# A two-layer graph network: which engine fetches the source rows of a few tiles

## The edit

In layer 1, tiles 0 and 1 of the last of every 32 chunks are no longer gathered by GpSimd. SP fetches the one and ACT the other, with 128 one-row DMAs of 128 bytes each, in 32 pieces of four rows that are spread over 29 chunks (three of them have two pieces). The loops of all engines over the chunks of layer 1 become 32 chunks long, where they had four or eight. TensorE adds the fed chunk's rows with a matmul per tile in place of one for all four. In layer 2, SP and ACT now each fetch one tile of the same chunk of every 16, eight rows per chunk; ACT's own chunk in 32 goes. SP reads the window starts of four chunks at once, and loads the gather's indices at another chunk.

```diff
-    ACT_ROWS = 5
-    ACT_FED_AT = SUP - 1
+    LONG = 32
+    NLONG = (NCH - 2) // LONG
+    FED_P = 2
+    PIECE = 4
...
+        def feed(eng, f, lone, piece, landed):
+
+            _, at = nc.values_load_multi_w_load_instructions(
+                fed_ids[lone.half][0:1, f * P + piece * FED_ROWS:f * P + (piece + 1) * FED_ROWS], engines=(eng.engine,),
+                min_val=0, max_val=NPAD - 1, skip_runtime_bounds_check_because="a source node's number is below the number of nodes")
+            for k, row in enumerate(at):
+                p = piece * FED_ROWS + k
+                eng.dma_start(fed_rows[p:p + 1, lone.half, f, :], h_tab[ds(row, 1), :]).then_inc(landed[lone.half], 16)
+
+        def feed_step(eng, f, lead, u, lone, after, landed):
+
+            first = FED_AT - lead - SUP + 1
+            if u - first < SUP:
+                feed(eng, f, lone, u - first, landed)
+            elif after:
+                if u == first + SUP:
+                    eng.wait_ge(fed_ids_landed, 16 * after.ids_turn + 16)
+                    hold(eng)
+                feed(eng, f, after, u - first - SUP, landed)
...
+        def pieces_fed_at(at, first, last):
+
+            extra = [first + 7 * (k + 1) for k in range(P // PIECE - (last + 1 - first))]
+            if not at.feeds or not first <= at.i <= last:
+                return range(0)
+            n = at.i - first + sum(e < at.i for e in extra)
+            return range(n, n + 1 + (at.i in extra))
...
+        def feed_p(eng, f, piece, numbers):
+            for k, row in enumerate(numbers):
+                p = piece * PIECE + k
+                eng.dma_start(fed_p[p:p + 1, f, :], p_tab[ds(row, 1), :]).then_inc(fed_p_landed[f], 16)
...
 # SP, layer 1
+                    if at.i == 2 or s == 0:
+                        load_starts(c.quad, s)
+                    if s == 2 and at.i // SL + 1 < NQ:
+                        sp.wait_ge(prow_landed[0], 16 * TC * c.turn + 16 * TC)
+                        hold(sp)
+                        load_idx(c.quad + 1, 1 - at.i // SL % 2, idx_landed)
...
+                    for piece in pieces_fed_at(at, SL + 1, LONG + 1):
+                        feed_p(sp, 0, piece, p_row_numbers(sp, 0, piece))
...
 # GpSimd, layer 1 and layer 2
+                    gather(chunk_of(m, at), at.i // SL % 2, two, p_tab, prow, h1_summed, idx_landed, prow_landed,
+                           range(FED_P if at.fed else 0, TC))
...
-                gather(c, k, two, h_tab, rows, scattered, idx1_landed, rows_landed, range(u == FED_AT or act_fed(u, lone), TC))
+                gather(c, k, two, h_tab, rows, scattered, idx1_landed, rows_landed, range(2 if u == FED_AT else 0, TC))
...
# ACT, layer 1
+                pieces = pieces_fed_at(at, 3, LONG - 1) if at else []
...
+                numbers = [p_row_numbers(act, 1, piece) for piece in pieces]
                 if c:
                     relu_msg1(c)
+                for piece, rows_at in list(zip(pieces, numbers))[:1]:
+                    feed_p(act, 1, piece, rows_at)
                 if before:
                     relu_msg2(before)
                 if after2:
                     split_second(after2)
                 if after3:
                     split_first(after3)
+                for piece, rows_at in list(zip(pieces, numbers))[1:]:
+                    feed_p(act, 1, piece, rows_at)
...
# ACT, layer 2
-                at = lone.half * SUP + u
...
-                elif (at - 1) * ACT_ROWS < P:
-                    if at == 1:
-                        act.wait_ge(act_ids_landed, 16 * lone.act_turn + 16)
-                        hold(act)
-                    feed(at - 1)
+                feed_step(act, 1, 2, u, lone, after, act_row_landed)
...
# TensorE, layer 1
-                pe.wait_ge(prow_landed[s], 16 * TC * c.turn + 16 * TC)
-                pe.matmul(ps_h1[:, 0:P], prow[s][:, :, :].rearrange("p t o -> p (t o)"), ident[:, :], start=False, stop=True)\
-                  .then_inc(h1_summed[s], 1)
+                pe.wait_ge(prow_landed[s], 16 * at.tiles)
+                if at.fed:
+                    for f in range(FED_P):
+                        pe.wait_ge(fed_p_landed[f], 16 * P * at.turn + 16 * P)
+                        pe.matmul(ps_h1[f * H1:(f + 1) * H1, 0:P], fed_p[:, f, :], ident[:, :], start=False, stop=True)
+                    for t in range(FED_P, TC):
+                        ins = pe.matmul(ps_h1[t * H1:(t + 1) * H1, 0:P], prow[s][:, t, :], ident[:, :], start=False, stop=True)
+                else:
+                    ins = pe.matmul(ps_h1[:, 0:P], prow[s][:, :, :].rearrange("p t o -> p (t o)"), ident[:, :], start=False, stop=True)
+                ins.then_inc(h1_summed[s], 1)
```

More of the change, by code:

```diff
@@ L171, in gnn_two_layers @@
         qr_f = [sb(f"qr_f{s}", [3 * W, QR]) for s in range(SL)]
+        fed_p = sb("fed_p", [P, FED_P, H1])
+        fed_p_ids = [sb(f"fed_p_ids{f}", [1, P], i32) for f in range(FED_P)]
         qr_w = [sb(f"qr_w{s}", [3 * W, QR], bf16) for s in range(SL)]
@@ L177, in gnn_two_layers @@
         tile_sums = sb("tile_sums", [P, D])
[L178 to L181, removed]
+        fed_rows = h[2][:, 0:4, :].rearrange("p (k f) d -> p k f d", f=2)
+        fed_ids = [h[3].rearrange("p j d -> p (j d)")[0:1, 2 * k * P:2 * (k + 1) * P].bitcast(i32) for k in range(2)]
         bank = [ctx.enter_context(nc.psum_tensor(f"bank{k}", [P, 512], f32)) for k in range(8)]
@@ L225, in gnn_two_layers @@
         split_hi, split_lo = slot_sems("split_hi"), slot_sems("split_lo")
+        fed_p_ids_landed, fed_p_landed = slot_sems("fed_p_ids_landed", FED_P), slot_sems("fed_p_landed", FED_P)
         split_res, split_mid = sem("split_res"), sem("split_mid")
@@ L236, in gnn_two_layers @@
         pass1_ready, pass1_step = sem("pass1_ready"), sem("pass1_step")
-        fed_ids_landed, fed_row_landed = sem("fed_ids_landed"), slot_sems("fed_row_landed", 2)
-        act_ids_landed, act_row_landed = sem("act_ids_landed"), sem("act_row_landed")
+        fed_ids_landed = sem("fed_ids_landed")
+        sp_row_landed, act_row_landed = slot_sems("sp_row_landed", 2), slot_sems("act_row_landed", 2)
         block = ctx.enter_context(nc.Block())
@@ L344, in __init__ @@
             def __init__(self, m, two, half):
-                self.m, self.half, self.two = m, half, two
+                self.m, self.half = m, half
                 self.k = two * 2 + half
-                self.act_turn = m * (NSUP // 2) + two
                 self.turn = m * LONE_USES[half] + two
@@ L362, in superchunks @@
                 step(Chunk(m, quad, u % SL), u, quad % 2, m * (NQ // 2) + quad // 2, Lone(m, NSUP // 2, 0), None)
-        def act_fed(u, lone):
-            return u == ACT_FED_AT and lone.half == 1
         def tiles_gathered(c, u, lone):
-            if c.slot == ACT_FED_AT % SL:
-                return (c.m * (TC * SLOT_USES[c.slot] - NSUP // 2) + lone.two * (2 * TC * SUP // SL - 1)
-                        + (TC * ((lone.half * SUP + u) // SL + 1) - act_fed(u, lone)))
             if c.slot != FED_AT % SL:
@@ L373, in tiles_gathered @@
                 return TC * c.turn + TC
[L374 to L388, removed]
@@ L390, in pipelined @@
-        def pipelined(m_, eng, step):
[L393 to L404, removed]
+            return (c.m * (TC * SLOT_USES[c.slot] - 2 * (NSUP + 1)) + lone.k * (TC * SUP // SL - 2)
+                    + (TC * (u // SL + 1) - 2 * (u >= FED_AT)))
@@ new lines, in feed_step, with feed_first @@
+        def feed_step(eng, f, lead, u, lone, after, landed):
[7 more added lines that the diff above has]
+                feed(eng, f, after, u - first - SUP, landed)
+        def feed_first(eng, f, lead, m, landed):
+            eng.wait_ge(fed_ids_landed, 16 * Lone(m, 0, 0).ids_turn + 16)
+            hold(eng)
+            for piece in range(SUP - 1 - FED_AT + lead):
+                feed(eng, f, Lone(m, 0, 0), piece, landed)
@@ new lines, in gnn_two_layers, with __init__ @@
+        assert LONG % (2 * SL) == 0
+        class Long:
+            def __init__(self, m, long, i, tail=False):
+                self.i, self.long, self.turn = i, long, m * NLONG + long
+                self.feeds = 2 <= i and not tail
+                self.fed = self.feeds and i == LONG + 1
+                less = FED_P if i % SL == 1 else 0
+                fed_chunks = NLONG if tail else int(i >= LONG + 1)
+                self.tiles = (m * (TC * SLOT_USES[i % SL] - less * NLONG) + long * (TC * LONG // SL - less)
+                              + (TC * (i // SL + 1) - less * fed_chunks))
@@ new lines, in chunk_of, with longs, run @@
+        def chunk_of(m, at):
+            return Chunk(m, at.long * (LONG // SL) + at.i // SL, at.i % SL)
+        def longs(eng, m, step):
+            for i in range(2):
+                step(Long(m, 0, i))
+            with eng.Fori(0, NLONG) as long:
+                for i in range(2, LONG + 2):
+                    step(Long(m, long, i))
```

(104 more changed lines are left out.)

## What the kernel has to compute

```python
h = relu(layernorm(x))
# layer 1, per edge
src_f, dst_f = h[src], h[dst]
e = relu(concat([src_f, dst_f, edge_attr_64]) @ We1 + be1)        # 32 wide
e = relu(e @ We2 + be2)                                           # 128
e = relu(concat([dst_f, e]) @ Wn1 + bn1)                          # 64
e = relu(e @ Wn2 + bn2)                                           # 128
x = x + h + segment_sum(e, dst)
h = relu(layernorm(x))
# layer 2, per edge: a matrix for each of 8 edge types
msg = ((h @ W[etype])[src] + b[etype]) * edge_weight1
x = x + relu(segment_sum(msg, dst))
```

## The kernel as it stood

| | |
|---|---|
| median of 3 runs | 7930.05 us |
| the profiled execution, its time | 7925.78 us |
| its span in the trace | 7923.2 us |
| PE busy | 6824.3 us (86%) |
| DVE busy | 4298.0 us (54%) |
| ACT busy | 2360.7 us (30%) |
| GpSimd (POOL) busy | 5848.5 us (74%) |
| granted TensorE clock, 400 to 3,700 us (layer 1) | 1.00 |
| granted TensorE clock, 4,200 to 7,800 us (layer 2) | 0.88 |

### Profiler output for the unedited kernel

The page is one execution under the profiler, slowest core; times in us unless marked ns, Lnnn a source line. Parts: engine busy times, 40 slices in busy tenths (PEclk is TensorE's granted clock), DMA queues, the critical chain, the costliest instruction groups (busy, mean ns, idle before and its releaser), DMA issues. The chain is left out here.

```text
span 7923.2 us, 215368 instructions
## 1 busy us (share of the span) xinstructions
PE 6824.3 (86%) x52954; PEld 5277.4 (67%) x52954; DVE 4298.0 (54%) x15012; ACT 2360.7 (30%) x7307; POOL 5848.5 (74%) x6213
## 2 busy tenths in 40 slices
PE   7999999999999999999968887788878888778887
PEld 5666666666666666666656666666666666666666
DVE  5444444444444444444455555555555555555555
ACT  5444444444444444444430000000000000000000
POOL 4777777777777777777757777777777777777776
PEclk8999999999999999999988888988898888898888
DMA  5333333333333333333322222222222222222222
GB/s 140 87 86 87 87 86 87 87 86 87 87 86 87 87 86 87 87 86 87 87 84 56 56 56 56 56 56 56 56 56 56 56 56 56 56 56 56 56 56 78
DMA packets 630303, 585.31 MB, mean 74 GB/s; under 512 B 306227, under 2 KB 505147, under 8 KB 629228
## 3 DMA queue, kind: packets, MB, share of 16 engines
q1 hardware_dynamic: 422268, 325.27, 13.9%
q0 software_dynamic: 197856, 251.86, 13.8%
q10 hardware_dynamic: 9600, 1.60, 0.1%
HBM read 558.88 MB, written 19.27 MB: 73 GB/s over the span
## 5 line engine op out<-in xcount | busy, mean ns | idle before, releaser
L617 POOL DMA_INDIRECT shared<-p_tab,idx x3128 | 2951.7, 944 | 1041.6 <-issue 1039.8
L617 POOL DMA_INDIRECT rows_place<-h_tab,idx x3055 | 2882.4, 943 | 953.3 <-issue 833.8
L1209 PE MATMUL bank<-shared,rows_place 128*128 128x256 f32 x6110 | 1810.9, 447 | 611.2 <-DMA rows_place<-h_tab,idx 596.9
L1209 PEld LDWEIGHTS bank<-shared,rows_place 128*128 128x128 f32 x6110 | 1278.2, 219 | 874.5 <-DMA rows_place<-h_tab,idx 651.7
L1021 DVE SCALAR_TENSOR_TENSOR shared<-bank,key,late 128x256 f32<-128x256 f32 x3128 | 1291.3, 476 | 819.7 <-PE bank L1211 727.4
L775 ACT ACTIVATE h_place<-bank 128x256 f32<-128x256 f32 x782 | 299.6, 383 | 3474.6 <-PE bank L1211 3018.4
L1115 PE MATMUL bank<-h_sb,w_tile 128*128 128x128 f32 x6256 | 908.2, 288 | 70.0 <-DVE h_sb L932 0.9
L1115 PEld LDWEIGHTS bank<-h_sb,w_tile 128*128 128x128 f32 x6256 | 759.0, 191 | 280.0 <-DVE h_sb L932 280.0
L932 DVE TENSOR_SCALAR h_sb<-bank,be_col 128x128 f32<-128x128 f32 x782 | 274.2, 351 | 1236.0 <-PE bank L1108 1236.0
L1134 PE MATMUL bank<-wn_half,h_sb 128*128 128x128 f32 x6256 | 891.2, 286 | 0.0
L1222 PE MATMUL bank<-h_place,w_rel_sb 128*128 128x64 f32 x6256 | 860.6, 296 | 0.0
(11 more groups left out here) (94 smaller groups left out, 6333.4 us busy)
## 6 DMA issues: line engine op xcount, KB each, us to landing
rows_place<-in_dst_c SPq DMA_DIRECT2D x782, 192.0 KB
h_place<-h_tab SPq DMA_DIRECT2D x6272, 0.5 KB
shared<-in_edge_cols SPq DMA_DIRECT2D x782, 128.0 KB
shared<-p_tab,idx POOLq DMA_INDIRECT x3128
h_place<-h_tab ACTq DMA_DIRECT2D x3072, 0.5 KB
rows_place<-h_tab,idx POOLq DMA_INDIRECT x3055
qr_f<-qr_tab SPq DMA_DIRECT2D x782, 36.0 KB
idx<-in_src_t SPq DMA_DIRECT2D x393, 8.0 KB
```

Source lines behind the costliest of these rows:

```text
L617: pool.indirect_dma_start(out=rows_of[s][:, t, :], out_offset=None, in_=table, in_offset=bass.IndirectOffsetOnAxis(ap=idx[k][:, s * TC + t ...
L1209: pe.matmul(bank[s][:, 0:RW], there, hot_rel[s % 2][:, t, :], start=(t == 0), stop=(t == TC - 1))
```

## A guess before measuring

GpSimd's gathers were taken to set the time per chunk in both layers: 7,930 - 91 us for 73 gathers = 7,839, plus 8 us for late fed chunks, gives 7,847 us, range 7,832 to 7,890.

## Timing with the edit

Run time went up by 4.0%.

The changed kernel takes 8250.16 us (median of 8 runs, 8240.63 to 8255.11) against 7929.84 us of the kernel before (8 runs, 7927.6 to 7933.24): a ratio of 1.0402, 95% interval [1.0391, 1.0413]. It is 320 us slower, where 83 us of gain were forecast.

What follows compares the result with a forecast made beforehand.

Steps and rivals of the forecast that it cites:

- 73 gathers fewer are worth 73 x 1.248 = 91 us: GpSimd, both layers: 48 gathers go in layer 1 and 25 in layer 2, at 1.248 us each, 91 us saved.
- What may take some back is ACT: ACT's one-row DMAs: eight rows in layer 2 take about 4.6 us and some tenths, against GpSimd's 4.84 per chunk.
- ACT stands the added rows: ACT stays under GpSimd's 4.84 us per chunk in layer 2; layer 1's doubled pieces, about 1 us each, should be absorbed.
- hid between two activations as forecast: ACT in layer 1: four rows cost 1.54 us and fit into the 1.84 us between the starts of two ACTIVATEs.
- The 8 us that the forecast set aside for late fed chunks: Allowance of 8 us added to the forecast time for fed chunks that run late.
- The strongest way to the other side: ACT over 5 us per chunk paces layer 2, 125 us more there, layer 1 gains 60: about 7,990 us; slower 0.08.

## Afterwards

### Why the prediction was wrong

**Main cause.** In layer 1 of the changed kernel SP is the engine that sets the pace, and it is slower than GpSimd was. For each chunk it issues three large DMAs, and for 29 chunks in 32 it also reads four row numbers and issues four one-row DMAs: 4.8 to 5.4 us a step, 20.9 us for four chunks and 23.4 where one of them has eight rows (a doubled piece), against 20.0 for GpSimd's 16 gathers of 1.248 us each. Its waiting in 1,000 us of layer 1 fell from 339 to 27 us. With SP's rows alone taken back the kernel took 7866.69 us, with ACT's alone taken back 8244.41 us. With SP's row DMAs kept, but without the reading of their numbers (each group then fetches one row four times), it took 7834.41 us. So some 1.1 us of SP's step decides between 8,250 and 7,834 us: 0.8 us of reading numbers, and 0.26 us by which the four rows' issue is longer when each has a number of its own. How much the 0.8 us alone would have given wasn't tried.

**That 73 gathers fewer are worth 73 x 1.248 = 91 us.** Right as a price, and wrong as the forecast. Gathers set the time only as long as GpSimd is the slowest. Where SP had room, the sum held within 2 us: 91.9 us measured for 73 gathers (SP reads no row numbers), 59.7 for 49 (ACT alone feeds; 61.2 by the sum), and 31.6 for layer 2's 25 (no rows fetched in layer 1; 31.2 by the sum). The 7,834 us are close to this forecast's sum of 7,839, but they are another kernel's. In the changed kernel itself layer 2 gained 30 us, and layer 1 lost 351.

**"What may take some back is ACT."** This is the step that failed. The prediction priced the new work on ACT and had no term for the same work on SP, which in layer 1 already issued the three large loads of every chunk. SP's rows could have been read before the change: it issued for layer 1 in about two thirds of the time (339 us of waiting in 1,000), so it had 1.7 us of room in a chunk of 4.99 us. Four rows take 1.52 us to issue, behind a gap of some 1.0 us in which their numbers are read, 2.5 us in all. The reading of four window starts at once gave part of that back, but not enough: with SP's rows taken back, and the starts still read by four, SP waited 451 us in 1,000, which gives an estimate of 2.25 us of room per chunk (451 x 4.99 / 1,000), still under 2.5, and the doubled pieces come on top.

**That ACT stands the added rows.** Right. Five rows in 3.44 us, scaled to about 4.6 us for eight in layer 2, came out a little lower. ACT's timeline in layer 2 after the change:

```profile
5005.79 0.39 ACT L839 ACTIVATE h_place<-bank 128x256 f32<-128x256 f32 x1 [3.83 <-issue]
5006.76 3.03 ACTq L380 DMA_DIRECT2D h_place<-h_tab  x8
5010.00 0.38 ACT L839 ACTIVATE h_place<-bank 128x256 f32<-128x256 f32 x1 [3.76 <-issue]
5010.92 3.04 ACTq L380 DMA_DIRECT2D h_place<-h_tab  x8
5014.00 0.38 ACT L839 ACTIVATE h_place<-bank 128x256 f32<-128x256 f32 x1 [3.55 <-issue]
```

One fed chunk takes 4.21 us (5005.79 to 5010.00) or 4.00, under GpSimd's 4.84. In layer 1 ACT's four rows hid between two activations as forecast (1.56 us from 2075.21, between activations that start at 2075.08 and 2076.92), and the doubled pieces cost nothing that the total shows: the kernel in which SP reads no numbers gained its 91.9 us with ACT's rows, doubled pieces and all, in place. The 8 us that the forecast set aside for late fed chunks weren't needed there.

**The strongest way to the other side** named a slower kernel, at 7,990 us, but by ACT in layer 2. The form was right, an engine that issues single rows becomes the slowest; the engine and the layer were not.

**How SP's lateness reaches the end.** ACT splits a window three chunks ahead, and its instructions run in order. One of its waits in the changed kernel, with what came of it on PE and then on GpSimd (L755 reads the window that SP loads):

```profile
2082.10 0.23 ACT L760 ACTIVATE qr_w<-bank 64x96 bf16<-64x96 f32 x1
2084.27 0.25 ACT L755 ACTIVATE bank<-qr_f 64x96 f32<-64x96 f32 x1 [1.94 <-DMA qr_f<-qr_tab]
...
2086.54 0.41 PE L1212 MATMUL bank<-fold_tiles,tile_sums 128*128 128x32 f32 x2 [2.21 <-ACT tile_sums L768]
...
2091.79 0.94 POOL L674 DMA_INDIRECT shared<-p_tab,idx  x1 [0.92 <-PE bank L1170]
```

SP issued that load at 2081.21, behind the doubled piece that it began at 2075.69. ACT stood still for it (and then 1.1 us more for a second group of its own rows), then PE for ACT's results, then GpSimd for a slot that PE frees. The four slots hide SP's lateness for some chunks (ACT's six steps of 4.65 us between 2,051 and 2,080 us), but over the 29 chunks with rows it adds up. Only in the three chunks of each long loop that have none does SP catch up; there, and behind the first group of rows, it even waits for PE.

With four numbers read in one group the gap ahead of SP's rows was about 1.0 us, and 0.19 us without them, so the reading took 0.8 us. The Trainium skill, page "DMA: Bandwidth & Descriptors", section "Latency and other measured facts", puts the floor of a `tensor_load` (taken here as the reading of values into registers) at about 600 ns, with loads grouped by four to spread it. The trace agrees with such a floor.

**What stays open.** From one long loop's first index load (2,023.35 us) to the next (2,198.57) the changed kernel took 175.2 us, where GpSimd's gathers need 126 x 1.248 = 157.2. Of the 18 us between them, about 5 us SP spent waiting for PE (27 us in 1,000), and some 3 us it stood at the loop's return (its issue ended at 2193.24, the next began at 2196.53, and no wait for an engine is shown). The other 10 are SP's own steps. What those 3 us are wasn't taken apart; without the rows the same loops cost nothing. All this was read from one loop.

### What to carry to other kernels

When work moves from the slowest engine to others, price it on every engine that takes a share, as the time of its whole step against the new pace. An engine that only issues DMAs shows no busy time on the page; its room is in its waits and in the starts of its issues, here 339 us of 1,000. And the price of a one-row DMA at a computed address is the reading of its address too: per group of four rows 0.8 us beside 1.5 us of issue.

### What was not expected of the hardware

Reading four numbers into registers held SP up for about 0.8 us, and its four row DMAs were issued in 1.52 us when their addresses came from four registers just read, but in 1.26 us when all four used one register that it already held. Why the second differs wasn't tried.

One number held SP about as long as four. In the kernel before, SP reads each chunk's window start by itself ahead of the window's load; in the changed kernel most chunks need no reading there. One chunk of each, before and then after (the destinations' load, then the window's):

```profile
2007.29 0.34 SPq L497 DMA_DIRECT2D rows_place<-in_dst_c  x1
2008.68 0.81 SPq L504 DMA_DIRECT2D qr_f<-qr_tab  x1
```

```profile
2057.28 0.32 SPq L566 DMA_DIRECT2D rows_place<-in_dst_c  x1
2057.84 0.79 SPq L576 DMA_DIRECT2D qr_f<-qr_tab  x1
```

The gap is 1.05 us with one number read and 0.24 us with none: 0.8 us, as for four row numbers in one group. The instructions around the two readings weren't compared, so this is no price of a single load, but it suggests that fewer and larger groups would cost SP less. No run tried that.

TensorE's granted clock answered to the stalls. Windows of the changed kernel in layer 1 (us, PE, PEld, DVE, ACT and POOL busy, then the granted clock, the DMA share and GB/s):

```profile
2070.00:2080.00 10.00, 9.82 (x93) 7.68 (x92) 5.54 (x16) 5.14 (x15) 7.57 (x9) 1.00 0.23 57
2080.00:2090.00 10.00, 7.70 (x64) 5.53 (x62) 3.40 (x9) 4.21 (x13) 7.55 (x9) 0.92 0.40 87
2090.00:2100.00 10.00, 9.91 (x74) 8.05 (x70) 4.25 (x13) 3.56 (x10) 6.14 (x7) 0.74 0.32 87
```

PE stood still for 2.3 us of the middle window, and then the granted clock fell: the windows' means are 1.00, 0.92 and 0.74 of full speed, and the last two mix stretches at its two levels, 2.4 and 1.2 GHz. Over layer 1 the changed kernel had 0.94, where the kernel before had 1.00. In the last window PE was as busy as in the first and got through 74 matmuls in place of 93. But it isn't what sets the pace: a PE that limits would leave SP waiting for it, and SP waited 27 us of 1,000. No run changed the clock alone. The kernel in which SP reads no row numbers (7834.41 us) had 0.98 in layer 1 and lost nothing.
